# The first layer's last scan unit cut by token tiles, and four of GpSimd's low parts moved behind the second FFN's norm

### What does this kernel compute?

```python
for y in range(2):
    # scan: delta, B, C, u come from the context (conv + projections); z = layernorm(x)
    def step(state, xs):
        d_t, B_t, C_t, u_t = xs
        state = state * jnp.exp(d_t[..., None] * A) + (d_t * u_t)[..., None] * B_t[:, None, :]
        return state, jnp.einsum('ben,bn->be', state, C_t)          # sum over 16 states
    y_ = scan(step) + D[None, :, None] * u
    x = x + jnp.tanh(g_xattn[y]) * swap(y_ * silu(z))                # x: (4, 256, 256)
    # FFN: top 2 of 14 (layer 0) or 16 (layer 1) experts, and shared ones
    n = layernorm(x)
    x = x + jnp.tanh(g_ffn[y]) * moe(n)
```

### What was edited?

Two parts.

In the first layer, unit 7 (the last) is no longer scanned in two channel halves, weighed half by GpSimd and half by VectorE, and summed pairwise. VectorE now scans the first 128 tokens of its four rows, weighs them by C straight from PSUM (into the place of unit 4, so that the carries stay), scans the other 128 tokens, and gates the first tile ahead of weighing the second. GpSimd weighs unit 6 by tiles and unit 7 not at all. TensorE adds tile 0 of units 6 and 7 into the old bank and tile 1 into another (`ps_b`), into which tile 1's earlier sum is copied by ScalarE and added. Add, statistics and norm of tile 0 run ahead of tile 1's gate. The five idle products behind the turn of `gated` go, and GpSimd's `softplus_rest` moves between the two tiles' inverse standard deviations.

In the second layer's preparation, `lo(5)`, `down_lo(0)`, `down_lo(1)` and `lo(6)` come behind the norm ahead of the second FFN, with a wait for it on GpSimd, and the sum of the second scan's accumulators (`acc_sum`) comes one step of the FFN earlier.

```diff
@@ -84,6 +84,7 @@
 LAST_UNIT = NQ - 1
+SPARE_UNIT = LAST_UNIT - 3
 HIDDEN_LAG, TURN_LAG, DOWN_LAG = (0, 1), 3, (4, 4)
 HIDDEN_AT = {0: (0,), 1: (), 2: (), 3: (1,), 4: (2,), 5: (3, 4)}
@@ -110,6 +111,8 @@
 HIGH_PLACES = {0: 9, 1: 10}
 LAST_SPLIT, LATE_SPLIT_AT = 6, {1: 7, 2: 8}
 EARLY_DOWNS, DOWN_SLOTS = 2, (19, 19)
+LOW_LATER = (5, LAST_SPLIT)
 UNWEIGHED = (0, 1)
@@ -162,7 +165,8 @@
     o.extend([("brep", 0), ("brep", 1), ("crep", 0), ("decay", 0), ("prep", 1), ("bmul", 0)])
     for g in range(NQ):
-        o.append(("ccopy", g))
+        if g < LAST_UNIT:
+            o.append(("ccopy", g))
         if g + 1 < NQ:
             o.extend([("decay", g + 1), ("bmul", g + 1)])
         if g in LATE_AT and LATE_AT[g] != "dt":
@@ -177,14 +181,16 @@
         o.append(("cmul", g))
         if g in EARLY_SPLIT_AT:
             o.extend([("hi", (1, EARLY_SPLIT_AT[g])), ("lo", (1, EARLY_SPLIT_AT[g]))])
+        if g == LAST_UNIT - 1:
+            o.append(("sum", g - 2))
         if g + 1 < NQ:
             o.append(("crep", g + 1))
         if g == SKIP_UNIT:
             o.append(("skip_sum", 0))
-        if g >= 2:
+        if g >= 2 and g != LAST_UNIT - 1:
             o.append(("sum", g - 2))
-    o.extend([("sum", NQ - 2), ("late", 0), ("sum", NQ - 1)])
-    o.extend([("gate", 0), ("rest", 1), ("turn_y", 0), ("renorm", 0), ("turn_x", 0), ("x_parts", 0)])
+    o.extend([("sum_tile", (NQ - 2, 0)), ("sum_tile", (NQ - 1, 0)), ("late", 0), ("sum_tile", (NQ - 2, 1)), ("turn_gated", 0),
+              ("sum_early", 1), ("sum_tile", (NQ - 1, 1)), ("turn_gated", 1), ("renorm", 0), ("turn_x", 0), ("x_parts", 0)])
     slots, reps = {}, {}
@@ -195,9 +201,11 @@
             slots.setdefault(k + h, []).extend([("half_decay", (NQ + p, h)), ("half_scan", (NQ + p, h))])
         slots.setdefault(k + 2, []).append(("cmul", NQ + p))
     for j, k in SPLIT_AT.items():
-        slots.setdefault(k, []).extend([("hi", (1, j)), ("lo", (1, j))])
+        slots.setdefault(k, []).append(("hi", (1, j)))
+        if j not in LOW_LATER:
+            slots[k].append(("lo", (1, j)))
     for j in range(EARLY_DOWNS):
-        slots.setdefault(DOWN_SLOTS[j], []).extend([("down_hi", (1, j)), ("down_lo", (1, j))])
+        slots.setdefault(DOWN_SLOTS[j], []).append(("down_hi", (1, j)))
     def ffn(y):
         n = NP[y] * TOKENS[y]
@@ -267,8 +275,8 @@
             o.extend([("down", FIRST[y] + m) for m in down if 0 <= m < n])
             if y == 0:
                 o.extend(slots.get(k, []))
-                if k == n - 1:
-                    o.extend([("acc_sum", 1), ("hi", (1, LAST_SPLIT)), ("lo", (1, LAST_SPLIT))])
+                if k == n - 2:
+                    o.extend([("acc_sum", 1), ("hi", (1, LAST_SPLIT))])
             else:
                 if EARLY_DOWNS <= k + 1 < NP[1]:
                     o.extend([("down_hi", (1, k + 1)), ("down_lo", (1, k + 1))])
@@ -277,6 +285,9 @@
     ffn(0)
     o.extend([("own", 1), ("z_own", 1), ("gate", 1), ("turn_y", 1), ("renorm", 1), ("turn_x", 1), ("x_parts", 1)])
+    o.append(("lo", (1, LOW_LATER[0])))
+    o.extend([("down_lo", (1, j)) for j in range(EARLY_DOWNS)])
+    o.append(("lo", (1, LOW_LATER[1])))
     ffn(1)
     o.append(("add_ffn", 1))
     return o
...
@@ -570,6 +582,12 @@
             return NQ + NH * (g - NQ) + h
+        def sums(t):
+            if t:
+                return ps_b[:, 0:L].rearrange("p (h l) -> p h l", h=NH)
+            return ps_out[0][:].rearrange("p (h l) -> p h l", h=NH)[:, :, 0:P]
         def turn_bank(t):
             return (ps_x, ps_t)[t]
@@ -616,16 +634,18 @@
         def pool_weighted(g):
-            return g + 1 if g < LAST_UNIT - 1 else g + 2
+            return g + 1 if g < LAST_UNIT - 1 else LAST_UNIT + 1 if g <= LAST_UNIT else g + 1
         def wait_weighted(eng, g):
             eng.wait_ge(weighted_by_pool, pool_weighted(g))
             if g == LAST_UNIT:
-                eng.wait_ge(weighted_by_vector, 1)
+                eng.wait_ge(weighted_by_vector, NH)
         def state_read(g):
+            if g == SPARE_UNIT:
+                return summed, NQ
             return (summed, g + 1) if g < NQ else (acc_done, g - NQ + 1)
         def halve_conv(eng, ops, y):
@@ -659,17 +679,16 @@
         def unit(g):
             return state[:, g % STATES].rearrange("p (h i l) -> p h i l", h=NH, i=2)
-        def cmul(eng, ops, g, halves):
-            c = c_now[:, g % 2].rearrange("p (i l) -> p i l", i=2).unsqueeze(1)
+        early_sums = unit(SPARE_UNIT)[:, :, 0, P:L]
+        def cmul(eng, ops, g, toks):
+            c = c_now[:, g % 2].rearrange("p (i l) -> p i l", i=2)[:, :, toks].unsqueeze(1)
             eng.wait_ge(c_copied, g + 1)
-            if g == LAST_UNIT:
-                eng.wait_ge(scan_half, 1)
-            else:
-                eng.wait_ge(scan_done, g + 1)
-            states = unit(g)[:, halves]
-            return ops.tensor_tensor(states, states, c.broadcast_to([P, halves.stop - halves.start, 2, L]), ALU.mult)
+            eng.wait_ge(scan_done, g + 1)
+            states = unit(g)[:, :, :, toks]
+            return ops.tensor_tensor(states, states, c.broadcast_to([P, NH, 2, toks.stop - toks.start]), ALU.mult)
         steps = order()
         block = stack.enter_context(nc.Block())
@@ -762,9 +781,6 @@
             def lo(j):
-                if j == LAST_SPLIT:
-                    pool.wait_ge(acc_whole, 1)
                 pool.wait_ge(wide_hi_done, j + 1)
                 nc.gpsimd.tensor_tensor(wide_hl[:, j, 0], wide_raw[:, j, 0], high(j).bitcast(F32),
                                         ALU.subtract).then_inc(wide_lo_done, 1)
@@ -833,16 +849,11 @@
             for what, arg in steps:
                 if what == "cmul":
                     if arg < NQ:
-                        whole = slice(0, NH)
-                        parts = {LAST_UNIT - 1: (slice(0, 1), slice(1, NH)), LAST_UNIT: (slice(0, 1),)}.get(arg, (whole,))
-                        for part in parts:
+                        tiles = tuple(slice(t * P, (t + 1) * P) for t in range(NH))
+                        for part in {LAST_UNIT - 1: tiles, LAST_UNIT: ()}.get(arg, (slice(0, L),)):
                             cmul(pool, nc.gpsimd, arg, part).then_inc(weighted_by_pool, 1)
                     else:
                         cmul_own(arg)
-                elif what == "rest":
-                    pool.wait_ge(gated_done, NH)
-                    softplus_rest(pool, nc.gpsimd, arg)
                 elif what == "lo":
                     lo(arg[1])
                 elif what == "down_lo":
@@ -852,6 +863,11 @@
                 elif what == "renorm":
                     for t in range(TOKENS[arg]):
                         inverse_std(X_NORM[arg] + t)
+                        if arg == 0 and t == 0:
+                            pool.wait_ge(normed_done, 1)
+                            softplus_rest(pool, nc.gpsimd, 1)
+                    if arg:
+                        pool.wait_ge(normed_done, NH + 1)
                 elif what == "z_own":
                     for t in range(NH):
                         inverse_std(Z_NORM[1] + t)
@@ -991,6 +1007,8 @@
                     nc.scalar.preload_act_table_set("natural_log")
                     dt_log(1)
                     nc.scalar.preload_act_table_set("exp_and_others")
+                    act.wait_ge(gated_done, 1)
+                    copy(early_sums, ps_out[0][:].rearrange("p (h l) -> p h l", h=NH)[:, :, P:L]).then_inc(early_copied, 1)
                 elif what == "dt":
                     dt_in(1)
                     copy(sp_w[:, 0], dt_bank(1)[:]).then_inc(dt_taken, 1)
@@ -1108,24 +1126,31 @@
             def add_up(g):
+                wait_weighted(pe, g)
+                for i in range(2):
+                    mm = pe.matmul(ps_out[0][:], ident, unit(g)[:, :, i], start=False, stop=False)
+                mm.then_inc(summed, 1)
+            def add_tile(g, t):
                 if g == LAST_UNIT:
-                    for n, h in enumerate(reversed(range(NH))):
-                        pe.wait_ge(pair_added, n + 1)
-                        mm = pe.matmul(ps_out[0][:, h * L:(h + 1) * L], ident, unit(g)[:, h, 0], start=False,
-                                       stop=(h == 0))
-                elif g == LAST_UNIT - 1:
-                    for h in range(NH):
-                        pe.wait_ge(weighted_by_pool, g + 1 + h)
-                        for i in range(2):
-                            mm = pe.matmul(ps_out[0][:, h * L:(h + 1) * L], ident, unit(g)[:, h, i], start=False,
-                                           stop=False)
+                    pe.wait_ge(weighted_by_vector, t + 1)
                 else:
-                    wait_weighted(pe, g)
-                    for i in range(2):
-                        mm = pe.matmul(ps_out[0][:], ident, unit(g)[:, :, i], start=False, stop=False)
-                mm.then_inc(summed, 1)
+                    pe.wait_ge(weighted_by_pool, g + 1 + t)
```

(164 more changed lines are left out.)

### Where does the old version spend its time?

One profiled execution on the slowest core, in us unless ns is written; L12 is line 12 of the kernel. 1 busy time (PEld: TensorE's weight loads), 2 busy tenths in 40 slices (PEclk: granted clock), 3 DMA queues, 4 the chain that ended last, 5 costly groups with the idle time before them and its releaser, 6 DMA issues.

```text
span 147.6 us, 2255 instructions; the slowest of 8 cores (146.0 to 147.6 us)
## 1 busy us (share of the span) xinstructions
PE 126.9 (86%) x623; PEld 93.1 (63%) x623; DVE 122.2 (83%) x276; ACT 82.3 (56%) x179; POOL 92.4 (63%) x86
## 2 busy tenths in 40 slices
PE   6775557976698589997999999999999978999992
PEld 1343333322244289784888888889998436888892
DVE  0597999999999878999999999999938862867752
ACT  3258999999794031434746565564624413785440
POOL 4003197999985410001699999999997810199950
PEclk9999555699999999999999999999999999999999
DMA  4879999999534799925799662322022000000001
GB/s 120 166 229 348 326 314 222 315 326 356 185 62 87 195 341 290 357 94 72 147 112 176 204 182 65 115 80 71 0 75 71 0 0 2 0 0 4 0 0 36
DMA packets 11404, 21.21 MB, mean 144 GB/s; under 512 B 1760, under 2 KB 5632, under 8 KB 11392
## 3 DMA queue, kind: packets, MB, share of 16 engines
q1 hardware_dynamic: 11248, 20.94, 51.1%
q10 hardware_dynamic: 144, 0.13, 0.3%
HBM read 20.91 MB, written 0.16 MB: 143 GB/s over the span
## 4 chain that ended last, share of the span: by engine, by line
PE 54%; DVE 21%; DMA 8%; POOL 7%; issue 5%; ACT 2%; SPq 1%; DVEq 0%; POOLq 0%; ACTq 0%
PE ps_gu L1205 20%; PE ps_out L1246 9%; PE ps_gu L1220 7%; DVE state L1659 6%; PE ps_out L1262 4%; DMA ctx_t<-ctx_in 4%; POOL state L672 3%; DVE state L1646 3%; DMA z_normed<-cw_far 2%; POOL wide_hl L769 2%; DMA cw_far<-cw_t 2%; PE ps_b L1220 2%; PE ps_b L1089 2%; PE ps_b L1105 1%; PE ps_out L1127 1%
## 5 line engine op out<-in xcount | busy, mean ns | idle before, releaser
L1205 PE MATMUL ps_gu<-xn_next,wide_raw 128*128 128x256 f32 (+1 forms) x224 | 41.9, 335 | 0.5 <-ACT xn_next L862 0.5
L1205 PEld LDWEIGHTS ps_gu<-xn_next,wide_raw 128*128 128x128 f32 x224 | 35.7, 191 | 4.1 <-ACT xn_next L862 0.7
L1042 ACT ACTIVATE th<-ps_gu 128x256 f32<-128x256 f32 x29 | 11.1, 384 | 27.0 <-PE ps_gu L1205 22.2
L1246 PE MATMUL ps_out<-down_w,hid 128*128 128x256 f32 x88 | 22.0, 380 | 1.1 <-POOL hid L776 1.1
L769 POOL TENSOR_TENSOR wide_hl<-wide_raw,wide_hl 128x1024 fp32r<-128x1024 f32 x9 | 21.4, 2375 | 0.8 <-DVE acc_sum L1448 0.8
L1671 DVE TENSOR_TENSOR_SCAN state<-ps_x,state 128x512 f32<-128x512 f32 x16 | 19.6, 1223 | 0.5
L672 POOL TENSOR_TENSOR state<-state,c_now 128x1024 f32<-128x1024 f32 (+1 forms) x9 | 17.8, 2000 | 1.4 <-DVE state L1659 1.4
L1246 PEld LDWEIGHTS ps_out<-down_w,hid 128*128 128x128 f32 x88 | 15.8, 190 | 3.2 <-issue 1.5
L950 ACT ACTIVATE ps_x<-delta,a_neg 128x255 f32<-128x255 f32 x32 | 13.9, 467 | 4.9 <-DVE state L1671 4.3
L1659 DVE TENSOR_TENSOR_SCAN state<-ps_decay,state 128x1024 f32<-128x1024 f32 x7 | 16.0, 2279 | 0.0
L786 POOL TENSOR_TENSOR down_lo<-down_w,down_hi 128x512 fp32r<-128x512 f32 x9 | 11.4, 1296 | 6.9 <-DVE cw L1606 6.9
(11 more groups left out here) (207 smaller groups left out, 237.1 us busy)
## 6 DMA issues: line engine op xcount, KB each, us to landing
wide_raw<-wide_in SPq DMA_DIRECT2D x20, 512.0 KB, 12.0
down_w<-down_in SPq DMA_DIRECT2D x20, 256.0 KB, 12.5
pack<-pack_in SPq DMA_DIRECT2D x2, 273.0 KB, 7.3
c_more<-c_far SPq DMA_DIRECT2D x1, 512.0 KB, 5.5
c_now<-c_far SPq DMA_DIRECT2D x1, 512.0 KB, 6.4
conv_w<-conv_in SPq DMA_DIRECT2D x2, 133.0 KB, 3.9
x<-x_in SPq DMA_DIRECT2D x1, 256.0 KB, 4.3
z_normed<-cw_far SPq DMA_DIRECT2D x2, 128.0 KB, 5.8
```

What stands on the lines that cost most here:

```text
L1205: mm = pe.matmul(gu_bank(arg)[:, out_cols], wide_raw[:, j, 1, first:first + P], xn_next[:, d, tokens], start=(d == 0), stop=(d == NH - 1))
L1246: mm = pe.matmul(ps_out[tile][:, 0:D], hid[:, arg % HID_PLACES, at:at + P], down_w[:, j, blk * D:(blk + 1) * D], start=(j == blk == 0), st ...
```

### What were the times without the change?

| | |
|---|---|
| time, median of 3 | 149.79 us (148.48 to 149.89) |
| profiled execution, its own time | 149.45 us |
| span in the profile, slowest core | 147.6 us (cores: 146.0 to 147.6) |
| busy in the span | TensorE 126.9 us (86%), VectorE 122.2 (83%), GpSimd 92.4 (63%), ScalarE 82.3 (56%) |
| chain that ended last | PE 54%, DVE 21%, DMA 8%, POOL 7%, issue 5% |
| mean granted TensorE clock | 0.940 to 0.954 by core |

### What was predicted before the run?

It took a serial chain of small operations before each FFN, and TensorE within each FFN, as the bound. First-layer and second-layer gains and losses came out near nothing: 149.9 us, range 148.3 to 151.6.

### Did it help?

Slower: a run takes 2.6% more time than it did.

The changed kernel takes 153.20 us (152.18 to 153.32) against 149.19 (148.48 to 149.89) in the same comparison: 1.0257 times as long, 95% interval 1.0191 to 1.0322. By the ratio it is slower by about 3.8 us; the forecast was 149.9 with a range to 151.6. Some executions are slower as a whole, with a lower clock on part of the chip; the ratios leave them out and so differ a little from the quotient of the medians.

A forecast was written before the change was run, and what follows sets the result against it.

The forecast's parts named there:

- weight loads that start later in their queue: First FFN: transfer of C and eight loads wait for VectorE, about 1.1 us later; their tail delays the expert-weight store.
- a VectorE held up by GpSimd while it ranks the experts: Before the second FFN: four low parts, 7.2 us, delay expert weights 2 to 3 us; 0.5 to 1.5 us lost.
- half clock at the start of the first FFN: Without idle products TensorE is busy an estimated 1.6 of 4 us before it; half clock would end at about 153 us.
- the earlier ranking of the experts: Before the first FFN: tile 1's norm, and with it the ranking, gains only about 0.4 us.
- 0.4 us gained to 0.8 lost: First part's expected net: ranking about 0.4 us earlier, against late weight loads that delay the store of expert weights.
- The gain set against it: Between the FFNs: shorter sum, and inverse deviations no longer waiting for a low part, gain about 0.45 us.
- The norms of the first FFN: Ahead of the first FFN: tile 0's norm at an estimated 50.3 instead of 51.55 us, tile 1 gains about 0.4.

The follow-up runs named there:

- The low parts alone: Kernel before with only the four GpSimd low parts moved behind the second norm and the sum of accumulators earlier: 151.44 us, ratio 1.0087.

### Why was the prediction wrong?

The prediction named both mechanisms that made the kernel slower, weight loads that start later in their queue and a VectorE held up by GpSimd while it ranks the experts. It took each for small, and set gains against them; half clock at the start of the first FFN it took for a chance. It summed all to nothing, 149.9 us, where the kernel went from 149.19 to 153.20.

**The main cause: the eight 512 KB weight loads start 1.2 us later, and a 16 KB store pays for it.** The queue's transfer of C (its second half, for the second layer) now waits until VectorE has weighed the last unit's second tile, and the loads stand behind it in the same queue. Behind the loads stands the store of the first FFN's expert weights, for which GpSimd waits before it can weigh the hidden values. The prediction had all this, and set the earlier ranking of the experts against the late loads: "0.4 us gained to 0.8 lost". This is the step that failed: the mechanism was right, but the term was sized too small, at 0.8 us at most, where the first layer's part alone made the kernel 2.5 us slower. The ranking is 0.7 us earlier, but the store of its result takes 4.06 us instead of 2.52 and so lands 0.85 us later, and GpSimd's first weighing comes 1.0 us later on average. Being early at the ranking was worth nothing: on all 8 cores of both kernels the store landed 0.16 to 0.20 us behind the last of the eight loads, and that one came 0.85 us later. And the kernel's time is that of the slowest of 8 cores: the landing scatters, and TensorE's wait for the first weighing went from 0.25 to 1.47 us on average but to 2.82 us on the worst core. The prediction put one core's rows into the sum. With the transfer freed of VectorE and nothing else changed, the store took 1.85 us, and 2.7 of the 3.8 us were gone by the ratios, 2.1 of 4.0 by the medians; with the transfer merely delayed by 1.6 us in the kernel before, that kernel took 2.2 us more.

The Trainium skill ("DMA: Bandwidth & Descriptors", "Queues, rings and completion order") says that each DMA engine takes the descriptors of a ring in order. The runs agree: the store waited for the loads ahead of it, and its mean time went from 1.85 us with the loads at 5.5 us behind the last whole scan to 4.17 us with the loads at 8.3.

**The wait had a second price on some cores, the clock.** Behind a wait of 2.1 us the slowest core ran at 0.51 of full clock (1.2 of 2.4 GHz), and eight products took 3.04 us instead of 1.73. Another core of the same execution waited 2.27 us and kept full clock; counted from its last whole scan it reached the end of the first FFN 1.56 us earlier than the slowest. The prediction looked for half clock only ahead of the first FFN. Over the profiles of all eight kernels half clock followed seven of the twelve waits of 2.0 to 4.6 us, four of the seven with the first layer's part alone; why it spared the other five is open.

**The clock ahead of the first FFN, named as the strongest way to the slower side, is real, but not the main cause.** The changed kernel's profile shows full clock there on all cores; TensorE was busy 2.4 of the 4 us ahead of that FFN, where the prediction estimated 1.6. Three other kernels without the idle products showed half clock at that FFN's start on 2 or 3 of their 8 cores, with the ranking 1.0 to 3.0 us later. The prediction's price, an end at about 153 us, is that of the worst core: with the transfer freed of VectorE, one core ranked 2.9 us later and ended 2.9 us behind the cores at full clock, and that execution took 152.72 us. Over all executions it came to less: five idle products in gaps of TensorE took the fall away on all cores of the profile and brought that kernel from 1.0079 to 1.0026, about 0.8 us, or 1.6 by the medians.

**The ranking held up by GpSimd: right, the price a little low.** The prediction took from a sum of 1.29 us that a VectorE addition with both inputs in SBUF waits for GpSimd's instruction to end. It expected the expert weights of the second FFN 2 to 3 us later and 0.5 to 1.5 us lost, as TensorE had some 1.5 us of slack. Measured: 3.03 us later, of which TensorE stood idle for 1.46, and from the norm to the end 1.7 us lost (24.96 against 23.25 us). Two additions of 16 elements took 1.3 and 2.0 us instead of 0.2 each, and each ended 0.02 to 0.04 us behind a GpSimd instruction. With one input of each in PSUM they took 0.17 us, and the loss was gone although the low parts stayed. The Trainium skill ("SBUF — State Buffer", "SBUF: two separate sides") says that a VectorE operation with two SBUF inputs and a GpSimd one that reads SBUF exclude each other for a whole instruction. The trace agrees, down to 16 elements: 2.06 us beside an instruction of GpSimd of 2.41.

**The gain set against it was right on the core that it was read from, and smaller on the others.** Freeing the sum and the norms of a low part was to give 0.45 us. From TensorE's last product of the first FFN to the norm ahead of the second, core 7 took 6.67 us instead of 7.22, 0.55 less; the mean over the cores fell from 6.95 to 6.67, 0.28 less, and on the four cores that were not held up before it stayed at 6.67 or 6.68. So the loss of the second layer's part was about 1.4 us net by the profiles; alone it made the kernel 1.3 us slower.

**The norms of the first FFN were right.** The second tile's came 0.35 us earlier against a forecast of 0.4, as a GpSimd operation of 1.27 us stands between the two inverse deviations. That gain is real: with the transfer early and the idle products back, the second tile of x was added 0.86 us earlier than before (73.77 against 74.63 us), and what is left of 1.0026 is the low parts' loss less this.

The low parts alone cost 0.87%, the first layer's part alone 1.68%, both 2.57%. The sum fits; their intervals are 0.35 to 0.65% to either side, so an interaction of up to about 1.3 us would not show.

### What carries over to other kernels?

When work moves from one engine to another, look at what the queues wait for: a wait "until the last user" that fitted the old owner can now hold back large loads, and a small store behind them pays. Judge a shorter chain by the spread over cores, not by one core's rows. Keep VectorE operations with two SBUF inputs away from long GpSimd instructions, or give them one input in PSUM, above all in chains of tiny operations.

### What did the runs show that was not expected?

- A wait of TensorE can cost again in clock: with the first layer's part alone, core 7 waited 4.56 us, until 72.71 us, and its granted clock was 0.50 from 72 to 76 us.
- The time of a 16 KB store scattered from 1.42 to 4.13 us over the cores of the kernel with the low parts alone, whose first layer and queue are those of the kernel before (1.72 to 3.16 there). Its mean is 3.09 us there and 2.52 in the kernel before, so means over 8 cores of this store are good to about half a microsecond, no better.
